# Keys on the partitions: query and context splits at other places of a step, and a pair's probabilities in three groups of 1024 columns

### What does this kernel compute?

```python
def _cross_attention(q_in, kv_in, wq, bq, wk, bk, wv, bv, wo, bo, bias_k, bias_v):
    b, q_len, _ = q_in.shape          # 8 batches, 56 queries, D = 256
    t = kv_in.shape[1]                # 1500 keys
    qh = (q_in @ wq + bq).reshape(b, q_len, H, K)     # H = 16, K = 128
    kh = (kv_in @ wk + bk).reshape(b, t, H, K)
    vh = (kv_in @ wv + bv).reshape(b, t, H, K)
    kh = jnp.concatenate([kh, jnp.broadcast_to(bias_k, (b, 1, H, K))], axis=1)
    vh = jnp.concatenate([vh, jnp.broadcast_to(bias_v, (b, 1, H, K))], axis=1)
    logits = jnp.einsum('bqhk,bthk->bhqt', qh, kh) / scale
    weights = jax.nn.softmax(logits, axis=-1)
    ctx = jnp.einsum('bhqt,bthk->bqhk', weights, vh).reshape(b, q_len, H * K)
    return ctx @ wo + bo
# x = x + _cross_attention(layer_norm(x), context, ...)   twice, then x + mlp(layer_norm(x))
```

### Which lines change?

In a pair, the exponentials, the high parts and the low parts work on three groups of 1024 columns; VectorE's shift still goes by 512 columns. VectorE's query split leaves the maxima: it goes behind them in the step of a single tile, and between the shifts in the others. Its context splits go to other places too, and so do ScalarE's. TensorE's transposes of maxima and outputs stand behind other chunks.

```diff
-GROUPS = [CH // 2 if u < UNITS - 1 else CH // GRP for u in range(UNITS)]
+GROUPS = [CH // GRP] * UNITS
 def group(t, u, k):
-            return t[0:KC, 2 * W * k:2 * W * (k + 1)]
+            n = GRP * (W if pair(u) else P)
+            return t[0:KC, n * k:n * (k + 1)]
 # TensorE, all_scores
-                    if j == 1:
+                    if j == (1 if pair(u) else 3):
                         between()
 # TensorE, step
-                    weighted(i, b, u, 0, range(0, 4))
+                    first_at, next_at = (6, CH - 1) if not pair(nu) else (4, 9) if pair(u) else (3, 8)
+                    weighted(i, b, u, 0, range(0, first_at))
                     if not end:
                         turn_max(i, nb, nu, o_before())
-                    weighted(i, b, u, 0, range(4, 9))
+                    weighted(i, b, u, 0, range(first_at, next_at))
                     if not end:
                         spread_max(i, nb, nu)
...
-                        weighted(i, b, u, 1, range(0, 6))
+                        weighted(i, b, u, 1, range(0, 8))
                         turn_output(i, b, u, 0)
-                        weighted(i, b, u, 1, range(6, CH))
+                        weighted(i, b, u, 1, range(8, CH))
 # ScalarE, exponentials
-                    wait_apart(act, s["s_free"], CH // 2 * units(i, b, u) + k + 1)
+                    wait_apart(act, s["s_free"], CH // 2 * units(i, b, u) + 2 * k + 2)
 # ScalarE, step
-                    if not (last and u >= UNITS - 2):
+                    if not pair(u) and not end:
                         split_q(i, *later)
...
                         for j in range(CH // 2):
                             low_scores(i, nb, nu, j)
-                            if j % 2 and follows:
-                                split_ct(*context, j // 2)
+                        if follows:
+                            for j in range(3):
+                                split_ct(*context, j)
+                    if pair(u) and not (last and not pair(nu)):
+                        split_q(i, *later)
...
                     for k in range(GROUPS[nu]):
+                        if k == 0 and pair(u):
+                            scale_output(i, b, u, 0)
                         if k + 1 < GROUPS[nu]:
                             exponentials(i, nb, nu, k + 1)
                         if k == 0 and not pair(u):
                             split_cx(i, nb, 2)
-                        if k == 0:
                             scale_output(i, b, u, 0)
+                        if k == 2 and pair(u) and pair(nu):
+                            turn_output(i, b, u, 0)
+                            scale_output(i, b, u, 1)
                         high_probs(i, nb, nu, k)
-                        if k == min(2, GROUPS[nu] - 1) and pair(u):
+                        if k == 2 and pair(u) and not pair(nu):
                             turn_output(i, b, u, 0)
-                        if k == min(4, GROUPS[nu] - 1) and pair(u):
                             scale_output(i, b, u, 1)
 # VectorE, step
-                    if u == 0:
-                        split_cx(i, b)
-                    queries = () if last and u >= UNITS - 2 else (lambda: split_q(i, *later),)
-                    running_max(i, nb, nu, between=queries)
-                    follows = not pair(nu) and (not last or i == 1)
-                    context = (i + 1, 0) if last else (i, b + 1)
-                    if follows:
-                        split_ct(*context, 0)
+                    def beside_maxima(m):
+                        if u == 0 and m == 1:
+                            split_cx(i, b)
+
+                    def beside_shift(k):
+
+                        if not pair(nu) and (not last or i == 1):
+                            split_ct(*((i + 1, 0) if last else (i, b + 1)), k)
+                        if k == (1 if pair(nu) else 0):
+                            sums(i, b, u, 0)
+                        if k == (2 if pair(nu) else 0) and pair(u) and not (last and u >= UNITS - 2):
+                            split_q(i, *later)
+
+                    running_max(i, nb, nu, between=beside_maxima)
+                    if not pair(u):
+                        split_q(i, *later)
                     row_max(i, nb, nu)
-                    shift(i, nb, nu, (None, lambda: sums(i, b, u, 0)))
-                    if follows:
-                        split_ct(*context, 1)
-                        split_ct(*context, 2)
+                    shift(i, nb, nu, beside_shift)
```

More of the change, by code:

```diff
@@ L706, in low_probs @@
                     if not pair(u):
-                        if k < 2:
-                            wait_apart(pool, s["pv_group"], parts(i, *prev) + 4 + k)
+                        if k < 1:
+                            wait_apart(pool, s["pv_group"], parts(i, *prev) + 2)
                         else:
@@ L1149, in step @@
                         pe.wait_ge(s["o_back"], tiles(i, b, u) - (1 if pair(before[1]) else 0))
-                    weighted(i, b, u, 0, range(0, 4))
+                    first_at, next_at = (6, CH - 1) if not pair(nu) else (4, 9) if pair(u) else (3, 8)
+                    weighted(i, b, u, 0, range(0, first_at))
                     if not end:
                         turn_max(i, nb, nu, o_before())
-                    weighted(i, b, u, 0, range(4, 9))
+                    weighted(i, b, u, 0, range(first_at, next_at))
                     if not end:
                         spread_max(i, nb, nu)
-                    weighted(i, b, u, 0, range(9, CH))
+                    weighted(i, b, u, 0, range(next_at, CH))
                     if pair(u):
                         pe.wait_ge(s["m_ready"], units(i, nb, nu) + 1)
-                        weighted(i, b, u, 1, range(0, 6))
+                        weighted(i, b, u, 1, range(0, 8))
                         if last and u == UNITS - 2:
@@ L1412, in low_scores @@
                 if j % 2 == 0:
-                    wait_apart(act, s["p_lo"], groups(i, *after(b, u, -1)) + j // 2 + 1)
+                    wait_apart(act, s["p_lo"], groups(i, *after(b, u, -1)) + j // 4 + 1)
                 dst = xp[0:KC, W * j:W * (j + 1)].rearrange("p (c r) -> p c r", c=2)
@@ L1438, in high_probs @@
                     wait_apart(act, s["pv"], tiles(i, b, u))
-                elif k < 5:
+                elif not pair(u):
+                    wait_apart(act, s["pv_group"], parts(i, *before) + k // 2 + 1)
+                elif k < 2:
                     wait_apart(act, s["pv_group"], parts(i, *before) + k + 1)
@@ L1775, in split_q, with running_max @@
                 dve.tensor_tensor(lo, src, f(hi), ALU.subtract).then_inc(s["q_lo"], 1)
-            def running_max(i, b, u, order=range(CH // 2), between=()):
+            def running_max(i, b, u, order=range(CH // 2), between=None):
                 n, steps = units(i, b, u), maxima(i, b, u)
@@ L1807, in running_max @@
                                 .then_inc(s["run_max"], 1)
-                    if m < len(between):
-                        between[m]()
+                    if between is not None:
+                        between(m)
             def row_max(i, b, u):
@@ L1823, in row_max, with shift @@
                     .then_inc(s["neg_ready"], 1)
-            def shift(i, b, u, between=()):
+            def shift(i, b, u, between=None):
                 n, count = units(i, b, u), 2 if pair(u) else 1
@@ L1831, in shift @@
                 dve.wait_ge(s["m_ready"], n + 1)
-                for k in range(GROUPS[u]):
+                for k in range(CH // 2 if pair(u) else GROUPS[u]):
                     chunks, rows = (2, W) if pair(u) else (GRP, P)
-                    x = group(xp, u, k).rearrange("p (c r) -> p c r", r=rows)
+                    x = xp[0:KC, 2 * W * k:2 * W * (k + 1)].rearrange("p (c r) -> p c r", r=rows)
                     m = m_b[0:KC, 0:rows].rearrange("p (c r) -> p c r", c=1).to_broadcast([KC, chunks, rows])
@@ L1840, in shift @@
                         dve.tensor_tensor(x, x, m, ALU.add).then_inc(s["shifted"], 1)
-                    if k < len(between) and between[k] is not None:
-                        between[k]()
+                    if between is not None:
+                        between(k)
             def sums(i, b, u, t):
```

### What does the profiler show before the change?

The page is one execution under the profiler, slowest core; times in us unless marked ns, Lnnn a source line. Parts: engine busy times, 40 slices in busy tenths (PEclk is TensorE's granted clock), DMA queues, the critical chain, the costliest instruction groups (busy, mean ns, idle before and its releaser), DMA issues. The chain is left out here.

```text
span 1936.4 us, 40609 instructions
## 1 busy us (share of the span) xinstructions
PE 1695.1 (88%) x12516; PEld 1585.4 (82%) x12516; DVE 1247.1 (64%) x2350; ACT 1034.7 (53%) x2021; POOL 914.8 (47%) x688
## 2 busy tenths in 40 slices
PE   3689888876789998998998988899899899899897
PEld 3677777765579998998998987789899899899886
DVE  6577777756576566665665666866666666666664
ACT  2467666656355454555555555636546445545463
POOL 4445555523354534534534537554354453453473
PEclk8899999999899999999999999999999999999998
DMA  7777667554140100100100102411010010010021
GB/s 228 184 184 179 161 171 173 149 126 110 56 99 33 65 32 31 63 32 32 63 32 32 64 24 79 120 67 41 25 63 36 28 63 33 31 63 0 1 74 48
DMA packets 113943, 149.65 MB, mean 77 GB/s; under 512 B 25476, under 2 KB 99716, under 8 KB 113860
## 3 DMA queue, kind: packets, MB, share of 16 engines
q1 hardware_dynamic: 112516, 142.42, 26.7%
q10 hardware_dynamic: 1344, 6.19, 1.0%
HBM read 108.28 MB, written 3.42 MB: 58 GB/s over the span
## 5 line engine op out<-in xcount | busy, mean ns | idle before, releaser
L713 POOL TENSOR_TENSOR rr<-ar,rr 125x512 fp32r<-125x512 f32 x336 | 454.9, 1387 | 492.1 <-ACT rr L1443 343.7
L1008 PE MATMUL ps<-cx,rr 125*128 125x258 f32 x1344 | 405.0, 301 | 0.0
L1010 PE MATMUL ps<-cx,rr 125*128 125x256 f32 x1344 | 385.7, 287 | 0.0
L1012 PE MATMUL ps<-cx,rr 125*128 125x258 f32 x1344 | 385.5, 287 | 0.0
L761 PE MATMUL ps<-rr,ct 128*125 128x256 f32 x1152 | 329.9, 286 | 7.9 <-DVE ar L1838 6.1
L763 PE MATMUL ps<-rr,ct 128*125 128x256 f32 x1152 | 324.7, 282 | 0.0
L762 PE MATMUL ps<-rr,ct 128*125 128x256 f32 x1152 | 324.5, 282 | 0.0
L1008 PEld LDWEIGHTS ps<-cx,rr 125*128 125x128 f32 x1344 | 261.3, 194 | 1.8 <-issue 0.2
L1010 PEld LDWEIGHTS ps<-cx,rr 125*128 125x128 f32 x1344 | 262.2, 195 | 0.0
L1012 PEld LDWEIGHTS ps<-cx,rr 125*128 125x128 f32 x1344 | 261.7, 195 | 0.0
L1430 ACT ACTIVATE ar<-ar 125x512 f32<-125x512 f32 x336 | 208.0, 626 | 93.4 <-DVE ar L1838 72.0
(11 more groups left out here) (202 smaller groups left out, 3802.3 us busy)
## 6 DMA issues: line engine op xcount, KB each, us to landing
raw_t<-in_ctx_t SPq DMA_DIRECT2D x24, 1500.0 KB, 6.7
k<-khl SPq DMA_DIRECT2D x192, 187.5 KB
raw<-in_ctx SPq DMA_DIRECT2D x16, 1500.0 KB
raw<-in_ctx SPq DMA_DIRECT2D x8, 1408.0 KB
raw<-stat_scratch ACTq DMA_DIRECT2D x7, 750.0 KB, 3.9
w_raw<-in_wq SPq DMA_DIRECT2D x32, 128.0 KB, 2.5
w_raw<-in_wk SPq DMA_DIRECT2D x32, 128.0 KB, 2.9
w_raw<-in_wv SPq DMA_DIRECT2D x32, 128.0 KB, 2.2
```

Source lines behind the costliest of these rows:

```text
L713: pool.tensor_tensor(group(p[:, 1, :, :], u, k), x, f(group(p[:, 0, :, :], u, k)), ALU.subtract)\
L1008: pe.matmul(ps[:, bank, 0:D + 2], hi, cx[0:KC, c, 0:D + 2], start=c == 0, stop=False, skip_group_check=True)
L1010: pe.matmul(ps[:, bank, 0:D], hi, cx[0:KC, c, D + 2:CW], start=False, stop=False, skip_group_check=True)
L1012: mm = pe.matmul(ps[:, bank, 0:D + 2], lo, cx[0:KC, c, 0:D + 2], start=False, stop=c == CH - 1, skip_group_check=True)
```

### How fast was the old version?

| | |
|---|---|
| median of three runs | 1940.74 us |
| the profiled execution | 1938.15 us, span 1936.4 us |
| mean granted clock of TensorE | 0.962 |
| busy: TensorE (PE) / its weight loads (PEld) | 1695.1 us (88%) / 1585.4 us (82%) |
| busy: VectorE (DVE) / ScalarE (ACT) / GpSimd (POOL) | 1247.1 us (64%) / 1034.7 us (53%) / 914.8 us (47%) |

### What was predicted before the run?

TensorE was taken to set the end in the two attention stretches, standing still only in short, repeated waits. 1940.7 - 49 - 10 - 18 - 20 + 21 gave about 1865 us, 8 times in 10 between 1838 and 1900.

### Faster or slower?

New time over old: 0.9868, so faster.

The kernel after takes 1916.2 us (median of four runs, 1914.05 to 1917.48) where the kernel before takes 1942.09 us beside it: a ratio of 0.9868, 95% interval 0.9851 to 0.9885. It is faster by 26 us. The forecast was 1865 us, 76 us faster, with 1838 to 1900 us as its range; the time lies outside.

The account below looks back on a forecast made before the run.

Parts of the forecast that it names:

- 21 us of new waits of outputs: TensorE's waits for ScalarE's scaled outputs: 16 us after the single tiles plus 5 us in the other pair steps, added.
- the later transposes of maxima and outputs: TensorE's transposes put behind more chunks: minus 10 us for the single tile's maxima, minus 18 for outputs.
- most of the 49 us goes: TensorE's wait for VectorE's plain maxima before their transposes: with the query split out they follow the scores, minus 49 us.
- 27 us of lower clock: Lower clock after the 3.3 us wait in each of 16 batches: 27 us lost, 20 of them taken back.
- should shrink to a third: TensorE's 15.1 us wait for the single tile's maxima: shrinks with the later transposes behind six chunks, minus 10 us.
- the old 18.0 us: TensorE's wait for ScalarE before the transposes of an output: goes whole with the later transposes, minus 18 us.
- The 16 us after the single tile: Splits between the single tile's shifts delay ScalarE's exponentials and scaling of the pair's second output: about 1 us a batch.
- the other pair steps: Scaling of the second output stands behind two wide groups and just about meets TensorE: 5 us added.
- The forecast's slower case: Late scaling and wider first group hold TensorE over 2 us in nearly all 64 units: near 1960 us, chance 0.05.

### Why was the prediction wrong?

**The main cause.** The change joins two parts of opposite sign. Moving the query split out of the maxima is worth 73 us: done alone on the kernel before it gave 1869.97 us. The wide groups of 1024 columns give back 49 us: with six groups of 512 and all the rest of the change the kernel took 1867.18 us, with three groups 1916.2. The forecast priced the first part well and took the second for nearly free: it had 21 us of new waits of outputs for it, and nothing for GpSimd's low parts, which come later. The rest of the change, with the later transposes of maxima and outputs that the forecast put at up to 28 us, is worth 3 us beside the query split, no more than the runs scatter. That the kernel came out faster at all is due to the query split.

**Right: the maxima.** The step "take the query split out of the maxima and most of the 49 us goes" held. TensorE's wait fell from 49.2 to 1.8 us, with the whole change and with the one move alone.

**Right: the clock.** The forecast reckoned that the long wait cost 27 us of lower clock and took back 20. Before, the granted clock was 0.88 over the 7 us with that wait in them and 0.93 over the next 12 us, means of its two levels of 2.4 and 1.2 GHz; in the same two windows after the change it is 1.00, though a wait of 1.51 us stands 3.5 us ahead of the first. Over both attention stretches 22 us came back, by the estimate from the granted clock.

**Wrong: the wait for the single tile's maxima "should shrink to a third".** By transposes put later it was to lose 10 us; it gained 10.9, 15.1 to 26.0. The forecast left the first maximum of two SBUF inputs at its old length, 0.69 us; it took 1.82 in the median of 16. The cause is GpSimd: with wide groups ScalarE's first high part comes later, GpSimd starts later and is still working when VectorE wants two SBUF inputs. With the high parts made earlier, and the groups still wide, the maximum took 0.69 us, the wait fell to 8.2 us and the kernel took 1895.02 us. So without GpSimd beside it the wait does shrink, by 7 us and not by 10, and the later transposes aren't what does it: with the query split moved alone, and the transposes where they were, it fell to 8.1 us. That split, 1.47 us in one batch, had stood among the single tile's maxima too. The Trainium skill, SBUF — State Buffer, section Who interferes with whom, says that a VectorE instruction with two SBUF inputs contends with a GpSimd instruction that reads SBUF. The Trainium skill, SBUF — State Buffer, section SBUF: two separate sides, says that whichever of the two starts first has the shared ports for the whole instruction. The trace agrees: the maximum ended 0.55 us after GpSimd did, while VectorE's additions with one PSUM input took 1.42 us for four beside GpSimd and 0.74 for two once it had ended.

**Wrong in size: the outputs' waits.** The forecast let the old 18.0 us go and put 16 + 5 us of new ones in; the total measured is 37.4. The 16 us after the single tile came nearly as reckoned (0.95 us a batch, 13.5 in all), but not for the reason given, so that its size was luck: late exponentials were named, and in the trace ScalarE stands idle for 0.70 us there, until VectorE's sum, behind a context split, gives it the scale. Moving the context splits behind the single tile's shifts brought the exponentials forward and made all three splits meet GpSimd, 5.62 us for what takes 3.6 alone; the wait grew to 2.06 us and the kernel took 1935.98 us. For the other pair steps 5 us were forecast and 2.9 came, 0.2 us at a time. What the forecast missed whole is 1.5 us in the step of each batch's first pair, 20.9 us in all: there ScalarE scales the single tile's output behind two exponentials, now 1.06 us each, and a context split. Scaling it behind the first exponential gave 1898.99 us, 17 us back.

**The rival.** The forecast's slower case was that the late scaling and the wider first group hold TensorE over 2 us in nearly all 64 units, near 1960 us (its own terms, 1865 - 21 + 130, give 1974). The late scaling did hold TensorE, but for 1.5 us and once a batch, and the later groups held it for 1.6 us and once a batch, by way of GpSimd and VectorE's maximum.

**The account.** The forecast's 76 us became 26. The single tile's wait is 21 us off (+10.9 for -10), the outputs' 16 us off (+19.4 for +3), the maxima 2, and the clock 2 the other way: 37 of the 50. The profiled executions lie 22 us apart and not 26, and there 8 us came back in code that the change leaves alone. About 9 us in the two attention stretches stand in none of these terms; their cause stays open. Of the 49 us that the wide groups cost, the two lines of waits show 40 (37.4 + 26.0 against 15.2 + 8.4); the rest of it stays open.

### What carries over to other kernels?

When work moves into fewer, wider instructions, price it by its first result and not by its sum: here the groups saved ScalarE and GpSimd busy time (209.0 to 182.4 us of exponentials, 448.2 to 413.7 us of low parts against the same kernel with six groups) and cost the kernel 49 us, because the first high part, the low parts and a small scaling behind them all came later. Before an engine that runs in the background is shifted in time, list the instructions of VectorE with two SBUF inputs that its new place will meet, and price each at its length plus what is left of GpSimd's (here 0.69 + 1.28 us, where 1.83 were measured). Where a change has several parts, the one move that removes the long wait should be timed alone; it was worth more than the whole.

### What did the runs show of the hardware?

The size of the meeting between VectorE and GpSimd was not expected. A 125x512 maximum of two SBUF inputs took 0.69 us alone and 1.82 us beside GpSimd's 1024-column subtraction, and a 128x1000 split 1.19 us alone and up to 2.30 beside the single tile's 512-column ones. Where three splits met three of GpSimd's instructions both sides grew, to 5.62 and 5.72 us, from about 3.6 and 3.9. In the kernel before, the query split inside the maxima was such a case: its median over both its shapes was 1.41 us, and 0.69 with the same instruction moved behind the row maximum.

ScalarE's wide instructions start 0.95 us after one another and the narrow ones 0.52: half the instructions save 0.09 us for 1024 columns, about 9%.
